# Cross-attention and 4-bit feed-forward: column sums of squares in fp32 column tiles, a path of its own for the last batch, new orders

**Profile.** How to read it: one execution, slowest core, us unless ns; L and a number is a source line. 1 busy time by engine, 2 the same in 40 slices (tenths; PEclk the granted TensorE clock), 3 DMA queues, 4 the chain that set the end, 5 groups by cost and what they waited for, 6 DMA issues and landing times.

```text
span 1475.3 us, 27186 instructions
## 1 busy us (share of the span) xinstructions
PE 1431.8 (97%) x8352; PEld 1199.9 (81%) x8352; DVE 1243.1 (84%) x2156; ACT 999.5 (68%) x1685; POOL 906.1 (61%) x854
## 2 busy tenths in 40 slices
PE   6889999999999999999999999999999999999986
PEld 4578888888888888888888888888888888888864
DVE  6998888888888988888888888898888888888841
ACT  4577767667777766776766776776677676677640
POOL 4576567566557666656656656756665666665552
PEclk8999999999999999999999999999999999999998
DMA  4112231332232233223133223223322313322111
GB/s 133 56 60 72 85 100 44 100 100 86 71 100 69 74 100 100 71 86 99 44 100 100 86 71 100 65 78 100 99 70 88 96 47 100 100 86 72 58 58 72
DMA packets 73081, 121.44 MB, mean 82 GB/s; under 512 B 13344, under 2 KB 47136, under 8 KB 73056
## 3 DMA queue, kind: packets, MB, share of 16 engines
q1 hardware_dynamic: 73056, 121.13, 25.4%
HBM read 104.07 MB, written 17.04 MB: 82 GB/s over the span
## 4 chain that ended last, share of the span: by engine, by line
PE 93%; DVE 3%; ACT 2%; DMA 1%; issue 1%; POOL 1%; SPq 0%; DVEq 0%; POOLq 0%; ACTq 0%
PE tb L360 17%; PE ob L215 9%; PE ob L217 8%; PE ob L216 8%; PE yb L215 8%; PE yb L217 8%; PE yb L216 8%; PE kl L215 4%; PE kl L217 4%; PE kl L216 4%; PE ql L215 4%; PE ql L216 4%; PE ql L217 4%; PE kl L425 2%; PE tb L448 1%; PE tb L449 1%
## 5 line engine op out<-in xcount | busy, mean ns | idle before, releaser
L1283 POOL TENSOR_TENSOR qs<-qs,q_rz 128x512 f32<-128x512 f32 x256 | 267.8, 1046 | 316.3 <-DVE q_rz L950 316.3
L664 ACT CAST qT_hi<-tb 128x512 fp32r<-128x512 f32 x256 | 148.8, 581 | 137.2 <-PE tb L360 137.0
L215 PE MATMUL yb<-wT_hi,xT_hi 128*128 128x512 f32 x504 | 218.4, 433 | 1.4 <-DVE x1b L1031 0.8
L956 DVE TENSOR_TENSOR qT_lo<-tb,qT_hi 128x512 fp32r<-128x512 f32 x256 | 173.7, 678 | 50.5 <-ACT qT_hi L664 50.5
L968 DVE TENSOR_TENSOR kT_lo<-tb,kT_hi 128x512 fp32r<-128x512 f32 x256 | 170.9, 678 | 52.6 <-ACT kT_hi L686 52.3
L686 ACT CAST kT_hi<-tb 128x512 fp32r<-128x512 f32 x256 | 146.6, 586 | 94.3 <-PE tb L360 85.2
L217 PE MATMUL yb<-wT_hi,xT_lo 128*128 128x512 f32 x504 | 199.6, 396 | 0.0
L216 PE MATMUL yb<-wT_lo,xT_hi 128*128 128x512 f32 x504 | 199.2, 395 | 0.0
L932 DVE TENSOR_REDUCE q_max<-ql 128x8 f32<-128x512 f32 x256 | 174.9, 684 | 20.7 <-PE ql L217 20.4
L670 ACT ACTIVATE qs<-qs 128x512 f32<-128x512 f32 x256 | 161.3, 631 | 36.9 <-DVE qs L938 36.7
L962 DVE TENSOR_REDUCE k_nmax<-kl 128x1 f32<-128x1024 f32 x128 | 156.3, 1221 | 28.9 <-PE kl L217 28.0
(11 more groups left out here) (112 smaller groups left out, 3627.6 us busy)
## 6 DMA issues: line engine op xcount, KB each, us to landing
cx<-in_ctx_dram SPq DMA_DIRECT2D x32, 512.0 KB, 3.3
xa<-in_x_dram SPq DMA_DIRECT2D x32, 512.0 KB, 4.2
cx<-in_ctx_t_dram SPq DMA_DIRECT2D x32, 512.0 KB, 5.3
xr<-in_x_dram SPq DMA_DIRECT2D x32, 512.0 KB, 4.2
nrm<-rn_rows SPq DMA_DIRECT2D x32, 512.0 KB, 3.6
x1b<-in_f_bias_dram SPq DMA_DIRECT2D x32, 512.0 KB, 4.6
out_dram<-x1b SPq DMA_DIRECT2D x32, 512.0 KB, 3.2
xr<-in_q_t_dram SPq DMA_DIRECT2D x4, 256.0 KB, 4.3
```

What stands on the lines that cost most here:

```text
L215: pe.matmul(dst, w_hi, m_hi, start=start, stop=False)
L956: nc.vector.tensor_tensor(qT_lo[at], bank_of(t, "qT", i, d)[:].rearrange("p (j n) -> p j n", j=JC), qT_hi[at], ALU.subtract).then_inc(take ...
L1283: nc.gpsimd.tensor_tensor(v, v, q_rz[:, i % 4, :].unsqueeze(2).to_broadcast([P, HEADS, DH]), ALU.mult).then_inc(q_scaled, 1)
```

**Timings so far.**

| what | value |
|---|---|
| median of three runs | 1475.29 us |
| profiled execution, its own time | 1477.0 us |
| its span | 1475.3 us |
| TensorE busy | 1431.8 us (97%) |
| VectorE busy | 1243.1 us (84%) |
| ScalarE busy | 999.5 us (68%) |
| GpSimd busy | 906.1 us (61%) |
| share of TensorE in the chain of waits | 93% |
| GpSimd, low part of the squares (`lo_sq`) | 83.3 us, 64 of 1302 ns |
| one fp32 product of 512 columns on TensorE (`spread_scale`, at 47.99 us, in the chain) | 1.06 us, two records, its end included |

**Task.**

```python
def attention(q, k, v, Wq, Wk, Wv, Wo, bo, g):        # q = layernorm(x); k = v = ctx
    qh, kh, vh = project(q, Wq), project(k, Wk), project(v, Wv)    # 8 heads of 64
    qh = softmax(qh, axis=-2) * SCALE                  # over a head's 64 rows
    kh = softmax(kh, axis=-1)                          # over the 1024 positions
    context = einsum('bhdn,bhen->bhde', kh, vh)
    out = einsum('bhde,bhdn->bhen', context, qh).reshape(b, HIDDEN, -1)
    out = einsum('bcn,oc->bon', out, Wo) + bo[None, :, None]
    norm = maximum(sqrt(sum(out * out, axis=1, keepdims=True)), 1e-12)   # over 128 channels
    return out / norm * g * sqrt(128)

x = x + attention(layernorm(x), ctx, ctx, ...)
x = x + layernorm(x) @ dequantize_4bit(weight_q4, weight_scale).T + bias   # 1024 x 1024
```

**Modification.** It has three parts. Squares: ScalarE squares once, into fp32, and the sums are four fp32 matmuls a half, each with 32 columns of ones on its own 32 columns of the array, instead of two fp32r matmuls of 512 columns on the high and low parts. Last batch: the squares are the stationary operand, so the sums land with one column on 128 partitions; GpSimd raises them, ScalarE makes diagonals of them, TensorE spreads them with ones into PSUM, and VectorE goes on in halves, with the transposes and the final store in halves too. Lists: all five engines have new ones, with the fill (t up to 2) and the drain (from t = 31) written out.

```diff
                 def squares(half, d):
-                        pe.matmul(bank[:], ones_r[:], sq_hi[:], start=True, stop=False)
-                        pe.matmul(bank[:], ones_r[:], sq_lo[:], start=False, stop=True).then_inc(turned["ss"], 1)
+                        for k in range(4):
+                            n = slice(half * HALF + k * P, half * HALF + (k + 1) * P)
+                            if last(t, d):
+                                mm = pe.matmul(bank[:, k:k + 1], sq[:, n], ones_p[:, 0:1], start=True, stop=True)
+                            else:
+                                mm = pe.matmul(bank[32 * k:32 * k + 32, 0:P], ones_p[:, 0:32], sq[:, n], start=True, stop=True)
+                        mm.then_inc(turned["ss"], 1)
...
+                def spread_last(half, d):
...
+                        for k in range(4):
+                            n = slice(half * HALF + k * P, half * HALF + (k + 1) * P)
+                            mm = pe.matmul(kl[:, n], ones_p[:], xa[:, n], start=True, stop=True)
+                        mm.then_inc(rn_spread, 1)
...
                 def leave_out(half, d):
-                        nc.scalar.activation(sq[:], ob[:], ACT.Square, bias=bo_c[:]).then_inc(sq_done, 1)
-                        wait(act, turned["ss"], 2, t, d, half)
-                        nc.scalar.activation(sq_hi[:], ob[:], ACT.Square, bias=bo_c[:]).then_inc(sq_hi_done, 1)
+                        nc.scalar.activation(sq[:, halves(half)], ob[:], ACT.Square, bias=bo_c[:]).then_inc(sq_done, 1)
...
                 def row(half, d):
-                        nc.scalar.copy(nrm[0:1, halves(half)], bank_of(t, "ss", half, d)[0:1, :]).then_inc(taken["ss"], 1)
+                        nc.scalar.copy(nrm[:, half * P:(half + 1) * P], bank_of(t, "ss", half, d)[:, 0:P]).then_inc(taken["ss"], 1)
...
+                def diag_last(half, d):
...
+                        for k in range(4 * half, 4 * half + 4):
+                            nc.scalar.activation(xa[:, k * P:(k + 1) * P], ident[:], ACT.Identity, bias=zero,
+                                                 scale=ss_l[:, k:k + 1]).then_inc(diag_done, 1)
...
+                def floor_last(half, d):
...
+                        nc.vector.tensor_tensor(ss_l[:, 4 * half:4 * half + 4], bank_of(t, "ss", half, d)[:, 0:4],
+                                                floor_c[:, 0:4], ALU.max).then_inc(taken["ss"], 1)
...
+                def o_times_last(half, d):
...
+                        nc.vector.tensor_tensor(o1[:, halves(half)], kl[:, halves(half)], o1[:, halves(half)],
+                                                ALU.mult).then_inc(o_scaled, 1)
...
+                def pow_last(half, d):
...
+                        nc.gpsimd.tensor_tensor(v, v, pow_half[:, 0:4], ALU.pow).then_inc(rl_done, 1)
...
-                def lo_sq(half, d):
```

More of the change, by code:

```diff
@@ L37 @@
     -1: (
[6 rows of a table removed]
+),
[8 rows of a table added]
+),
[5 rows of a table added]
+    B - 1: (
+        ("ss", 0, -1), ("ss", 1, -1), ("qT", 0, 0), ("qT", 1, 0), ("qT", 2, 0),),
+    B: (
+        ("qT", 3, -1),),
+    B + 1: (
+        ("qT", 4, -2), ("qT", 5, -2), ("qT", 6, -2), ("xT", 0, -3), ("qT", 7, -2), ("xT", 1, -3),
+        ("ss", 0, -2), ("ss", 1, -2), ("xT", 0, -2), ("xT", 1, -2),),
 }
@@ L178, in wait, with nth, last @@
             until(eng, semaphore, t * per + (delay * per + n))
+        def nth(per, t, delay, n):
+            return t * per + (delay * per + n)
         def live(t, delay):
             return not isinstance(t, int) or 0 <= t + delay < B
+        def last(t, delay):
+            return isinstance(t, int) and t + delay == B - 1
         def y_bank(batch, half):
@@ L222, in _ @@
         def _(sp):
[L223 to L233, removed]
             def iteration(t):
@@ L275, in store, with ld_c0, ld_x0, ld_wk @@
                 def store(d):
-                    if live(t, d):
-                        wait(sp, result, 2, t, d, 2)
-                        sp.dma_start(out_d[rows(d), :], x1b[:]).then_inc(stored, 16)
+                    if last(t, d):
+                        for half in range(2):
+                            sp.wait_ge(result, nth(2, t, d, half + 1))
+                            sp.dma_start(out_d[rows(d), halves(half)], x1b[:, halves(half)]).then_inc(stored, 16)
+                    elif live(t, d):
+                        sp.wait_ge(result, nth(2, t, d, 2))
+                        sp.dma_start(out_d[rows(d), :], x1b[:]).then_inc(stored, 16)
+                def ld_c0():
+                    sp.dma_start(cx[:], c_d[0:P, :]).then_inc(ctx_loaded, 16)
+                def ld_x0():
+                    sp.dma_start(xa[:], x_d[0:P, :]).then_inc(x_loaded, 16)
+                def ld_wk():
+                    sp.dma_start(raw[:, 1, :], wk_t).then_inc(raw_loaded[1], 16)
+                def ld_wq():
+                    sp.dma_start(raw[:, 0, :], wq_t).then_inc(raw_loaded[0], 16)
+                def ld_wv():
+                    sp.dma_start(raw[:, 2, :].rearrange("p (j c) -> p j c", j=JC),
+                                 wv.rearrange("(j p) c -> p j c", p=P)).then_inc(raw_loaded[2], 16)
+                def ld_wo():
+                    sp.dma_start(raw[:, 3, :].rearrange("p (j c) -> p j c", j=JC),
+                                 wo_t.rearrange("(j p) c -> p j c", p=P)).then_inc(raw_loaded[3], 16)
+                def ld_step():
+                    for rows in range(2):
+                        sp.dma_start(step[NG * rows:NG * (rows + 1), :], scale_t).then_inc(step_loaded, 16)
+                def ld_small():
+                    sp.dma_start(bo_c[:], bo.rearrange("(c o) -> c o", o=1)).then_inc(small_loaded, 16)
+                    sp.dma_start(g_c[:], g.rearrange("a c o -> (a c) o")).then_inc(small_loaded, 16)
                 def ld_pair(v):
@@ L285, in ss_store @@
                 def ss_store(d):
-                    if live(t, d):
-                        wait(sp, taken["ss"], 2, t, d, 2)
-                        sp.dma_start(ss_d.rearrange("(o n) -> o n", o=1), nrm[0:1, :]).then_inc(ss_out, 16)
+                    if live(t, d) and not last(t, d):
+                        sp.wait_ge(taken["ss"], nth(2, t, d, 2))
+                        sp.dma_start(ss_d.rearrange("(e g n) -> g e n", e=2, g=4),
+                                     nrm[0:P:32, 0:2 * P].rearrange("g (e n) -> g e n", e=2)).then_inc(ss_out, 16)
@@ L290, in ss_load @@
                 def ss_load(d):
-                    if live(t, d):
-                        wait(sp, ss_out, 16, t, d, 16)
+                    if live(t, d) and not last(t, d):
+                        sp.wait_ge(ss_out, nth(16, t, d, 16))
                         sp.dma_start(ss8[:], ss_d.rearrange("(p k) -> p k", p=P)).then_inc(ss_in, 16)
                 def rn_store(d):
-                    if live(t, d):
-                        wait(sp, rn_done, 1, t, d, 1)
+                    if live(t, d) and not last(t, d):
+                        sp.wait_ge(rn_done, nth(1, t, d, 1))
@@ L298, in rn_store @@
                         sp.dma_start(rn_d.rearrange("(p k) -> p k", p=P), ss8[:]).then_inc(rn_out, 16)
                 def rn_load(d):
-                    if live(t, d):
-                        wait(sp, rn_out, 16, t, d, 16)
+                    if live(t, d) and not last(t, d):
+                        sp.wait_ge(rn_out, nth(16, t, d, 16))
                         sp.dma_start(nrm[:], rn_d.rearrange("(o n) -> o n", o=1).to_broadcast([P, N])).then_inc(rn_loaded, 16)
                 if isinstance(t, int) and t == -1:
+                    pass
+                elif isinstance(t, int) and t == 0:
@@ L306, in iteration @@
                     ld_pair(0)
[L307 to L329, removed]
-                else:
[L331 to L340, removed]
+                elif isinstance(t, int) and t == 1:
+                    ld_step(); ld_c0(); ld_wk(); ld_x0(); ld_pair(1); ld_wv(); ld_wq(); ld_ct(-1); ld_pair(2)
+                    ld_small(); ld_wo(); ld_c(0); ld_pair(3); ld_pair(4); ld_pair(5); ld_pair(6); ld_ct(0)
+                    ld_xa(0); ld_pair(7); ld_c(1); ld_bias(-1); ld_xr(-1); ld_ct(1); ld_xa(1); ld_c(2)
+                    ss_store(-1); ss_load(-1); rn_store(-1); rn_load(-1); ld_xa(2); ld_ct(2); ss_store(0)
+                elif isinstance(t, int) and t == 2:
+                    ss_load(-1); ld_xr(-1); ld_c(2)
+                elif isinstance(t, int) and t == B - 1:
+                    rn_store(-2); rn_load(-2); store(-3); ld_bias(-2); ss_store(-1); ss_load(-1); ld_xr(-1)
+                    rn_store(-1); rn_load(-1); store(-2); ld_bias(-1); ss_store(0); ss_load(0); rn_load(0)
+                elif isinstance(t, int) and t == B:
+                    ld_xr(-1); rn_store(-1)
+                elif isinstance(t, int) and t == B + 1:
+                    store(-3); ld_bias(-2)
+                else:
+                    rn_store(-2); rn_load(-2); store(-3); ld_ct(1); ld_bias(-2); ld_xa(1); ld_xr(-1)
```

(105 more changed lines are left out.)

860 lines of the change are left out of this document (249 added, 611 removed), and 19 rows, old and new, of tables (T_EDGE, T_ORDER).

**Estimate beforehand.** TensorE was taken to bound the steady part, with its idle time counting only in fill and drain. From 1475.3 us, minus 0 (squares), 10 (drain) and 5 (fill), the forecast was 1460 us, between 1448 and 1471.

**Effect.** Faster: a run takes 0.83% less time than it did.

| what | before | after |
|---|---|---|
| median of five runs each | 1475.62 us (1473.09 to 1479.12) | 1465.07 us (1464.38 to 1466.86) |
| ratio, 95% interval | | 0.9917 (0.9903 to 0.9931) |
| span of the profiled execution | 1475.3 us | 1462.8 us |

A forecast was written before the change was run, and what follows sets the result against it.

The forecast's parts named there:

- What bounds it: Steady part: TensorE is busy all 1254.00 us between 146 and 1400 us; what other engines lose there shortens nothing.
- The drain: Last batch's path from last output half to transposes: 21.6 to 10 us; about 10 of 20.0 us TensorE idle go.
- The fill: Before the steady part: new lists can win only part of TensorE's 24.2 us idle time, counted as 5 us.
- The steady part: the step that failed: Over 31 batches, cheaper squares (0.46 to about 0.4 us a half) and one more fp32 group cancel: 0 us, 8 either way.
- The way to the other side: Squares: column tiles run one after another, about 0.85 us a half, adding 24 us, near 1484 us; chance of slower 0.08.

**Why the prediction was right, and where it was not.**

The forecast was 1460 us, between 1448 and 1471, and faster; the kernel takes 1465.07 us against 1475.62 us before. The main cause of the gain is the last batch's own path: with that batch put back on the ordinary path, through DRAM and back, the kernel took 1475.73 us, 10.7 us more than with the change and no faster than before (a ratio of 0.9991, 0.9977 to 1.0004). In the traces the fill gains 7.2 us, the drain 14.3 us, and the steady part loses 9.0 us; the prediction had 5, 10 and 0. That the sum came within about 5 us is in part luck: the edges gave 6.5 us more than was counted and hid most of the steady loss.

**What bounds it.** The prediction said that in the steady part only TensorE's time counts, and that ScalarE's second square and GpSimd's low part come out for nothing. That held. ScalarE lost 51 us and GpSimd 55 us of busy time, and the steady iteration did not get shorter but went from 43.62 to 43.94 us.

**The drain.** The prediction took the last batch's path from 21.6 to an estimated 10 us and counted 10 us. The mechanism was right: four DMAs (1.19, 1.50, 1.38 and 3.43 us) gave way to a diagonal and a spreading matmul, and the steps behind them went in halves; the path came out at 12.1 us. Of the 9.5 us that it lost, 5.3 lie between the sums and the multiply, where the DMAs were. The addition also moved from GpSimd (2.35 us) to VectorE (1.28 us), which the prediction did not mention. The size was too small: from the same step of iteration 31 to the end the kernel gained 14.3 us. With the last batch on the ordinary path the drain took 76.3 us against 64.9 us, so 11.4 us of it belong to the short path. TensorE's idle time behind that step fell from 19.3 to 6.8 us, 12.6 and not 10 us, and its busy time by 1.7 us. The latter fits the clock: before, TensorE waited 8.0 us at one place in the drain, its granted clock from that step on was 0.91 of full speed, and behind the wait eight of the last feed-forward's matmuls came 0.43 us apart instead of 0.23 us; after, the clock was 1.00 throughout. The prediction had no term for that.

**The fill.** 5 us were counted, and 7.2 us came: 3.2 us less idle time and 4.0 us less busy time, the latter with a granted clock of 0.97 and not 0.94. The prediction counted idle time alone. The size is not sharp, since three executions with the new fill lists and the new squares began iteration 3 between 165.99 and 169.29 us. With the new squares alone in the kernel before, iteration 3 began 2.5 us earlier than before, so the lists may be worth as little as 4.7 of the 7.2 us. With the old fill lists under the new steady lists the kernel took 1475.42 us, 10.4 us more than with the change, and iteration 3 began 11.8 us later. That shows that the new steady lists need the new fill lists, but it does not give their worth, since the old ones were made for another steady list. How the gain divides between the order of the loads and the order of the steps was not tried.

**The steady part: the step that failed.** The prediction said that the new squares (about 0.4 us a half against 0.46 us) and one more fp32 group in a batch would cancel, at 0 us with 8 us either way. Its pace for two column tiles, 0.068 us a record, came from the attention product's own length of 1.09 us; from its start to the next start it takes 1.02 us, or 0.064 us a record. That mattered little. The squares and the new list together cost 9.0 us over the 28 iterations that can be compared, outside even that margin, or 0.32 us a batch. Two parts make it up. The first, 0.16 us, is what the squares and the new places of the fp32 groups cost. The eight records take 0.35 us a half, even less than was thought, which saves 0.22 us a batch. But they now stand behind transposes, and four transposes take 0.53 us and not 0.36 us when such a group follows, twice a batch: +0.34 us. The attention product stands behind a 512-column matmul and no longer behind transposes, which makes its entry 0.07 us cheaper. And one more step from an fp32 group back to fp32r makes some 0.10 us. The sum is 0.15 us. In the old places the squares are no gain either: with the new squares alone in the kernel before, the period rose by 0.13 us and the whole kernel took 1478.74 us, no faster than before (1476.85 us on that chip). The second part, again 0.16 us, is a wait that the prediction did not look for in the new lists: VectorE's split of the keys stands behind the statistics of x1, which wait for GpSimd's 2.4 us addition; the split ends at 727.63 us and the transposes that need its bank start at 727.69 us. With those two VectorE steps exchanged, and nothing else, the period fell from 43.93 to 43.78 us and the kernel took 1459.09 us.

**The way to the other side.** The prediction named tiles that run one after another, at 0.85 us a half and 1484 us. With all four matmuls on one column tile, a half took 1.00 us and the kernel 1505.58 us, so this way was also priced too low. The tiles do run side by side, about 2.9 times as fast as one after another (1.00 / 0.35). The Trainium skill, in "TensorE: Matmul & The Clock Gate", section "Part 3: Packing small matmuls — row/col tiling", has it that matmuls on different tiles of the array run concurrently; the trace agrees, for fp32 too.

**What to carry to other kernels.**

Work out what the bounding engine does with a cheaper instruction in its place in the list, start to start with the neighbours on both sides, and not from the instruction's own duration: here 0.46 us became 0.35 us twice a batch, and the batch got longer by 0.13 us. A long dependent path in the drain is paid once but in full, and a short one without DRAM and in halves was worth 11.4 us, while the 106 us of busy time taken off ScalarE and GpSimd, which had time to spare, shortened no steady batch. Price an order of work on the bounding engine by its changes of kind, too: here the entries and exits of the fp32 groups ate what the shorter squares saved. When lists are laid out anew, look in each engine for a step that others need and that stands behind a wait for a third engine; one exchange of two steps took the kernel from 1465.07 to 1459.09 us.

**What the runs showed of the hardware.**

A busy share of 100% did not mean that TensorE did not wait. After the change the profile has it busy for 1253.68 of 1254.00 us, and yet the exchange of two steps on VectorE took 0.16 us of waiting out of each batch. A matmul of 512 columns is shown as 0.39 us long and the next can start after 0.23 us, so a wait of up to 0.16 us hides in the overlap; here the transposes started 0.35 us after the matmul ahead of them. Start-to-start times showed it, and the busy share did not.

Going in and out of fp32 costs time. An fp32r matmul of 512 columns that follows another starts 0.23 us after it; the first one behind an fp32 group holds the next one off for 0.32 to 0.34 us, and one of 256 columns for 0.20 instead of 0.12 us. Before a group in column tiles the matmul ahead takes 0.33 instead of 0.23 us, and four transposes ahead 0.53 instead of 0.36 us. With all four sums on one column tile the transposes ahead still took 0.52 us. The Trainium skill, in "TensorEngine Tiling (Array Packing)", section "Key Properties", says that a change of tiling mode drains TensorE; the entries of 0.10 and 0.17 us agree with it, though no run here separates a drain from other costs of the entry. The exit cost also stands behind transposes of the full 128 by 128 (691.09 to 691.41 us), where the tiling doesn't change, so it is not of that kind, and no run here isolates what it is.

Behind the long wait the clock was lower. Before the change, after a wait of 8.0 us in the drain, 512-column matmuls came 0.43 us apart at first and then 0.23 us again; after the change, with no wait over 0.8 us there, they came 0.23 us apart from the start.
